# Reordering the prologue of a pipelined attention stage: second token tile earlier, first V projection later, gamma on its own semaphore

## The chip, the cores and the metric

One Trainium2 chip, of which the kernel uses one core. The metric is the device time of one execution in microseconds; the number reported is the median of several executions. Times in the rows below are microseconds from the first instruction of the profiled execution.

## What is computed

A small vision tower over 8 images of 5x128x128. Everything before `_L0_ffn_ref` belongs to the stage that this case is about:

```python
def reference(x, ...):
    tokens = patchify(x)                      # 8 x 256 tokens of 320 features
    h = layernorm(tokens @ W) * gamma         # 256 features      (tokenizer)
    xn = layernorm(h)
    q, k, v = xn @ Wq.T + bq, xn @ Wk.T + bk, xn @ Wv.T + bv       # 16 heads of 16
    cw = exp(einsum(q_c, k) - max)            # 64 slots per head, per sequence position
    norm = cumsum(cw)                         # along the sequence of 8
    k_c, v_c = cumsum(cw * [k, v]) / norm
    sw = softmax(q / (sqrt(16) * exp(beta)) . k_c)
    h = h + (sw . v_c) @ Wo.T + bo
    h = h + ffn(layernorm(h))                 # shared unit and top-2 of 8 experts
    h = h + attn(layernorm(h)) ...            # plain softmax over cosine similarities
    h = h + tanh(layernorm(h) @ Wa @ Wb @ Wc + bias)
```

All arithmetic is float32.

## The kernel before, in words

The 2048 tokens are cut in `NT` = 16 tiles of 128. Four stages follow one another: `attention_stage` (tokenizer and the first attention for all 16 tiles), `shared_stage`, `routed_stage` and `final_stage`. Each is a block in which every engine has a program of its own, and the engines meet only at semaphores.

In `attention_stage` the order of work is written out by hand. Every engine runs `for k in ITER` with k from -3 to 18; one pass of the loop does the steps of several tiles: token product and first norm of tile k+2, projections and logits of tile k+1, scores of tile k, output of tiles k-1 to k-3. The step helpers are named after what they do, and each begins with waits (`ge(engine, semaphore, value)`) on what it needs. The passes k = -2 and k = -1 are the prologue.

The steps of tile t that matter here:

- TensorE (PE): `tok` (line 341, 6 instructions into `pTok`), `x1_transpose` (L212), `project_k` and `project_q` (L231, 8 instructions each), `cw_logits` in two halves (L308), `project_v` (L253, into `pV`, which is the same PSUM area as `pK`), `qk` in two halves (L293), `cw_transpose` (L370), `norms` (L201), and once `out_bias` (L398). Later `scores` (L224), `w_transpose` (L362), `weights_of_values` (L387), `values` (L265).
- VectorE (DVE): `stats0`, `norm0`, `scale0` (statistics of the token product, its normalisation into `h0`, the product with `gamma`, L703), `stats1`, `norm1` (second norm into `x1`, L712), `logit_max`, `logit_shift` (`cwd`), `mask_qk` (`qkm`). After `out_bias` it forms `bos` (L744) and increments `bo_ok`.
- ScalarE (ACT): moves out of PSUM: `move_x1T`, `move_k`, `move_q`, `move_v` (L489), `exp_cw` (`cwT`, L518), `move_cw` (`cw`), `log_norms`, `inverse_norms` (`rn`).
- GpSimd (POOL): `rsqrt` (L565), `add_bias` (needs `bo_ok`, L578), `weigh` (`w`, L571).
- SyncE (SP) and ACT issue the loads at the start; SP then loads the token tiles t = 2 to 15 and large weights, each when `tok_mm` shows that an earlier token product is done.

`x1_transpose(1)` waits for `bo_ok`, since `pX1T` and `pBo` are the same PSUM area. The wait in `tok` for tile 0 is on `tok_in` reaching 32, which both the load of `wtok` and that of `gamma` increment by 16.

Of the kernel before, what the change touches and what calls it, by code (L numbers as in the profile page):

```python
# [13 lines left out]
P = 128  # L14
# [27 lines left out]
def ge(eng, sem, value):  # L42

    if isinstance(value, int) and value <= 0:
        return
    eng.wait_ge(sem, value)
# [12 lines left out]
def attention_stage(nc, ctx, io, keep):  # L59
# [6 lines left out]
    def sem(name):  # L66
        return ctx.enter_context(nc.semaphore(name))
# [3 lines left out]
    gamma = sb("gamma", [P, D])  # L71
# [60 lines left out]
        h2_ok x2_ok w_ok h1b_ok""".split()  # L132
    s = {n: sem("A_" + n) for n in names}
    x_in = [sem("A_x_in0"), sem("A_x_in1")]
    tok_in, proj_in, log_in, out_in = sem("A_tok_in"), sem("A_proj_in"), sem("A_log_in"), sem("A_out_in")
    c_ok, e_in, k_ok, z_ok = sem("A_c_ok"), sem("A_e_in"), sem("A_k_ok"), sem("A_z_ok")
    bo_mm, bo_ok = sem("A_bo_mm"), sem("A_bo_ok")

# [12 lines left out]
    def within(t):  # L151
        return 0 <= t < NT

    with nc.Block() as block:

        @block.sync
        def _(sp):
            sp.dma_start(xt[:, 0], io["x"][0]).then_inc(x_in[0], 16)
            sp.dma_start(wtok[:], io["wtok"]).then_inc(tok_in, 16)
            sp.dma_start(gamma[:], io["gamma"].partition_broadcast(P)).then_inc(tok_in, 16)  # L160
            sp.dma_start(xt[:, 1], io["x"][1]).then_inc(x_in[1], 16)
            sp.dma_start(qc[:], io["qc"]).then_inc(log_in, 16)
            sp.dma_start(mask64[:], io["mask64"]).then_inc(log_in, 16)
            sp.dma_start(mask[:], io["mask"]).then_inc(log_in, 16)
            for a in range(2):
                sp.dma_start(mask_sw[:, HB * a:HB * a + HB], io["mask"][:, swapped(a)]).then_inc(log_in, 16)
            sp.dma_start(wo[:], io["wo"]).then_inc(out_in, 16)
            sp.dma_start(bo[:], io["bo"].partition_broadcast(P)).then_inc(out_in, 16)
            sp.dma_start(wg[:], io["wg"]).then_inc(out_in, 16)
            for t in range(2, NT):  # L170
                ge(sp, s["tok_mm"], t - 1)
                sp.dma_start(xt[:, t % 2], io["x"][t]).then_inc(x_in[t % 2], 16)
                if t == 2:
                    sp.dma_start(keep["rowid"][:], io["rowid"]).then_inc(keep["row_in"], 16)
                if t == 3:
                    sp.dma_start(keep["ws12"][:], io["ws12"]).then_inc(keep["ws_in"], 16)
                if t == 4:
                    sp.dma_start(keep["ws3"][:], io["ws3"]).then_inc(keep["ws_in"], 16)
                if t == 6:
                    for n in ("strict", "ones", "rc"):  # L180
                        sp.dma_start(keep[n][:], io[n]).then_inc(keep["r_in"], 16)
                if t == 5:
                    sp.wait_ge(z_ok, 1)
                    sp.dma_start(keep["xs"].rearrange("(p j) d -> p j d", p=P),
                                 keep["zeros"][:, :].unsqueeze(1).broadcast_to([P, NS, D])).then_inc(keep["xs_zero"], 16)
                    sp.dma_start(keep["tagged"].rearrange("(j p) c -> j (p c)", p=P), io["blank"]).then_inc(keep["tag_fill"], 16)
            sp.wait_ge(keep["ws_in"], 32)

        @block.tensor
        def _(pe):  # L190
# [137 lines left out]
            def tok(t):  # L328
                ge(pe, s["x2T_ok"], t - 3)
                if t == 1:  # L330
                    ge(pe, s["h0_ok"], 1)
                if t == 2:
                    ge(pe, s["h0_ok"], 2)
                if t == 3:
                    ge(pe, s["h0_ok"], 3)

                if t == 0:
                    pe.wait_ge(tok_in, 32)
                ge(pe, x_in[t % 2], (t // 2 + 1) * 16)
                for c in range(KF):  # L340
                    last = mm(pTok, xt[0:FK[c], t % 2, c, :], wtok[0:FK[c], c, :], start=c == 0, stop=c == KF - 1)  # L341
                last.then_inc(s["tok_mm"], 1)
# [58 lines left out]
            for k in ITER:  # L401
                if within(k + 1):
                    x1_transpose(k + 1)
                if within(k - 1):
                    values(k - 1)
                if within(k):
                    scores(k)
                if within(k - 1):
                    o_transpose(k - 1)
                if within(k + 1):  # L410
                    project_k(k + 1)
                    project_q(k + 1)
                    cw_logits(k + 1, 0)
                if within(k - 2):
                    x2_transpose(k - 2)
                if within(k + 1):
                    cw_logits(k + 1, 1)
                    project_v(k + 1)
                    qk(k + 1, 0)
                    qk(k + 1, 1)  # L420
                if within(k + 2):
                    tok(k + 2)
                if within(k - 1):
                    out_project(k - 1)
                if within(k):
                    w_transpose(k)
                if within(k + 1):
                    cw_transpose(k + 1)
                if within(k - 2):
                    router(k - 2)  # L430
                if within(k):
                    weights_of_values(k)
                if within(k + 1):
                    norms(k + 1)
                if k == -1:
                    out_bias()

        @block.scalar
        def _(act):
# [91 lines left out]
            for k in ITER:  # L531
                if within(k - 2):
                    move_oT(k - 2)
                if within(k):
                    move_k(k)
                    move_q(k)
                if within(k - 1):
                    exp_scores(k - 1)
                if within(k - 3):
                    move_x2T(k - 3)  # L540
                if within(k):
                    move_v(k)
                    exp_cw(k)
                if within(k - 1):
                    move_wT(k - 1)
                if within(k):
                    move_cw(k)
                    log_norms(k)
                    inverse_norms(k)
                if within(k + 1):  # L550
                    move_x1T(k + 1)
                if within(k - 3):
                    move_logits(k - 3)

        @block.gpsimd
        def _(pool):
# [28 lines left out]
            for k in ITER:  # L585
                if k == 3:
                    tag_rows()
                if within(k):
                    add_bias(k)
                if within(k + 1):  # L590
                    rsqrt(k + 1, 1, ve1, r1)
                if within(k - 2):
                    rsqrt(k - 2, 2, ve2, r2)
                if within(k):
                    weigh(k)
                if within(k + 2):
                    rsqrt(k + 2, 0, ve0, r0)

        @block.vector
        def _(dve):  # L600
# [89 lines left out]

            def stats0(t):
                ge(dve, s["tok_mm"], t + 1)
                if t == 0:
                    dve.wait_ge(tok_in, 32)
                stats(t, 0, pTok, st0, mv0, ve0)

            def norm0(t):
# [2 lines left out]

            def scale0(t):
                ge(dve, s["h0_ok"], t + 1)
                v.tensor_tensor(h2_all[:, t, :], h0[:], gamma[:], ALU.mult).then_inc(s["h1_ok"], 1)  # L703

            def stats1(t):
# [7 lines left out]
                    .then_inc(s["x1_ok"], 1)  # L713

            for k in ITER:
                if within(k + 1):
                    scale0(k + 1)
                    stats1(k + 1)
                    norm1(k + 1)
                if within(k - 1):  # L720
                    mask_values(k - 1)
                if within(k - 2):
                    stats2(k - 2)
                if within(k - 1):
                    divide(k - 1)
                if within(k - 2):
                    norm2(k - 2)
                if within(k):
                    normalize(k)
                    score_max(k)  # L730
                    score_shift(k)
                if within(k + 1):
                    logit_max(k + 1)
                    logit_shift(k + 1)
                    mask_qk(k + 1)
                if within(k + 2):
                    stats0(k + 2)
                if within(k - 1):
                    residual(k - 1)
                if within(k + 2):  # L740
                    norm0(k + 2)
                if k == -1:
                    dve.wait_ge(bo_mm, 1)
                    v.tensor_tensor(bos[:], pBo, bo[:], ALU.add).then_inc(bo_ok, 1)  # L744
# [931 lines left out]
```

## Time and profile before

| | |
|---|---|
| median of 3 runs | 704.28 us (704.06 to 705.43) |
| the profiled execution: its own time | 712.23 us |
| the profiled execution: its span | 710.4 us |
| mean granted TensorE clock | 0.963 |
| PE busy | 648.2 us (91%) |
| DVE, ACT, POOL busy | 349.9, 294.3, 222.6 us |

The span is the time from the first to the last instruction of the profiled execution. Busy times of an engine are sums over its instructions; an engine that isn't the bound may idle at no cost. In a timeline row the first number is the start, the second the length of the merged instructions, then engine, line, operation, tile written and tiles read, count, and in brackets the idle time of the engine before it and what ended it. "PE" rows are matmuls, "PEld" rows their weight loads, "SPq" and "ACTq" rows DMA issues.

### The profile page before, as it was taken

The numbers are of one execution on the slowest core, as the hardware profiler recorded it, in microseconds if no ns is written. First come the engines' busy times: TensorE is split into PE (matmuls) and PEld (weight loads), VectorE is DVE, ScalarE is ACT, GpSimd is POOL, SyncE is SP. The second block draws the span as 40 slices with busy tenths as digits, with TensorE's granted clock in tenths as the row PEclk, the third lists the DMA queues.
The fourth block names the chain that finished last, engine by engine and source line by source line (L and its number), as shares of the span: only waits on it lengthen the run. The fifth ranks groups of instructions, "written<-read, shape, count | busy, mean of one in ns | idle before, by whom it ended". The sixth has DMA issues, their size and how long they took to land. (4 is left out here: it accounts for less than half of the span.)

```text
span 710.4 us, 17390 instructions
## 1 busy us (share of the span) xinstructions
PE 648.2 (91%) x6429; PEld 490.0 (69%) x6430; DVE 349.9 (49%) x729; ACT 294.3 (41%) x701; POOL 222.6 (31%) x268
## 2 busy tenths in 40 slices
PE   2989899999999999669999999699999999937997
PEld 1657677777777777556777777477777777726885
DVE  2257688888788888536222222122222222218964
ACT  1235555655665665324323232133232232204774
POOL 0023123222222223200777750022222222248931
PEclk9999999999999999959999999899999999987999
DMA  5202800000000000009302430111212111354012
GB/s 173 74 20 73 288 24 23 14 14 13 14 14 13 14 2 3 2 25 405 142 16 60 127 103 15 41 58 59 66 59 66 60 59 66 103 177 135 6 41 75
DMA packets 32446, 48.74 MB, mean 69 GB/s; under 512 B 5328, under 2 KB 28432, under 8 KB 32000
## 3 DMA queue, kind: packets, MB, share of 16 engines
q1 hardware_dynamic: 27136, 37.63, 16.0%
q0 software_dynamic: 4528, 9.39, 4.0%
q8 instruction: 44, 0.72, 0.4%
q10 hardware_dynamic: 720, 0.86, 0.4%
q14 instruction: 18, 0.15, 0.1%
HBM read 29.21 MB, written 18.68 MB: 67 GB/s over the span
## 5 line engine op out<-in xcount | busy, mean ns | idle before, releaser
L1119 POOL DMA_INDIRECT ys<-yo,row_of x39 | 37.4, 958 | 166.9 <-DVE yo L1193 165.3
L571 POOL TENSOR_TENSOR w<-ex,rn 128x1024 f32<-128x1024 f32 x16 | 37.7, 2356 | 109.7 <-ACT ex L500 109.7
L819 DVE TENSOR_TENSOR ro_h<-ro_sil,ps 128x352 f32<-128x352 f32 x39 | 20.3, 521 | 93.3 <-PE ps L779 93.3
L565 POOL TENSOR_TENSOR r<-ve,mhalf 128x1 f32<-128x1 f32 x48 | 26.3, 547 | 121.5 <-DVE ve L625 121.5
L796 PE MATMUL ps<-w_all,ro_hT 128*128 (+1 forms) x234 | 57.2, 380 | 0.7 <-ACT ro_hT L810 0.7
L771 PE MATMUL ps<-w_all,ro_xT 128*128 x156 | 54.6, 473 | 1.1 <-ACT ro_xT L1176 1.1
L779 PE MATMUL ps<-w_all,ro_xT 128*128 x156 | 53.1, 463 | 0.0
L803 ACT ACTIVATE ro_sil<-ps 128x352 f32<-128x352 f32 x39 | 18.1, 463 | 82.9 <-PE ps L771 82.9
L803 ACT ACTIVATE sh_sil<-ps 128x352 f32<-128x352 f32 x32 | 14.8, 463 | 85.5 <-PE ps L771 85.5
L819 DVE TENSOR_TENSOR sh_h<-sh_sil,ps 128x352 f32<-128x352 f32 x32 | 16.7, 521 | 63.6 <-PE ps L779 63.5
L796 PE MATMUL ps<-ws_all,sh_hT 128*128 128x256 f32 (+1 forms) x192 | 46.8, 380 | 0.6 <-ACT sh_hT L810 0.6
L771 PE MATMUL ps<-ws_all,sh_xT 128*128 128x352 f32 x128 | 44.6, 471 | 1.0 <-ACT sh_xT L918 1.0
L796 PEld LDWEIGHTS ps<-w_all,ro_hT 128*128 128x128 f32 (+1 forms) x234 | 41.6, 191 | 5.2 <-issue 1.0
L796 PEld LDWEIGHTS ps<-ws_all,sh_hT 128*128 128x128 f32 (+1 forms) x192 | 36.5, 191 | 10.7 <-ACT sh_hT L810 0.9
L779 PE MATMUL ps<-ws_all,sh_xT 128*128 128x352 f32 x128 | 43.8, 465 | 0.0
L1039 POOL DMA_INDIRECT tagged<-tags,slots x32 | 30.9, 966 | 33.0 <-DVE r_dm L1022 23.6
L341 PE MATMUL ps<-wtok,xt 128*128 128x256 f32 (+1 forms) x96 | 31.0, 447 | 8.2 <-DMA gamma<-in_gamma 8.2
L1193 DVE TENSOR_SCALAR yo<-ps,slot_tags 128x256 f32<-128x256 f32 x39 | 18.9, 484 | 39.8 <-PE ps L796 39.8
L771 PEld LDWEIGHTS ps<-w_all,ro_xT 128*128 128x128 f32 x156 | 28.5, 192 | 14.4 <-issue 4.5
L1045 POOL DMA_INDIRECT xs<-x_all,slots x32 | 30.8, 962 | 9.8 <-issue 9.8
L779 PEld LDWEIGHTS ps<-w_all,ro_xT 128*128 128x128 f32 x156 | 27.1, 194 | 8.9 <-issue 0.8
L523 ACT ACTIVATE wT<-ps 128x1024 f32<-128x1024 f32 x16 | 16.4, 1024 | 38.9 <-PE ps L362 38.9
(195 smaller groups left out, 1413.8 us busy)
## 6 DMA issues: line engine op xcount, KB each, us to landing
w_all<-in_w SPq DMA_DIRECT2D x1, 5632.0 KB, 16.9
xs<-zeros_all SPq DMA_DIRECT2D x1, 4992.0 KB, 18.2
xr<-xs SPq DMA_DIRECT2D x39, 128.0 KB, 2.0
yin<-ys SPq DMA_DIRECT2D x16, 256.0 KB, 3.2
xt<-in_x SPq DMA_DIRECT2D x16, 192.0 KB, 2.3
w_all<-in_w SPq DMA_DIRECT2D x1, 3072.0 KB, 23.8
hb<-h_all SPq DMA_DIRECT2D x16, 128.0 KB, 2.6
hin<-hb SPq DMA_DIRECT2D x8, 256.0 KB, 4.0
```

The source lines that it names most:

```text
L341: last = mm(pTok, xt[0:FK[c], t % 2, c, :], wtok[0:FK[c], c, :], start=c == 0, stop=c == KF - 1)
L565: nc.gpsimd.tensor_tensor(r[:], ve[:], mhalf[:], ALU.pow).then_inc(s[f"r{n}_ok"], 1)
L571: nc.gpsimd.tensor_tensor(w[:, :, :].rearrange("p j c -> p (j c)"), ex[:], rn[:], ALU.mult)\
L771: last = nc.tensor.matmul(u["gate"][par], u["xT"][:, par, c, :], w(c)[0], start=c == 0, stop=c == KD - 1)
L779: last = nc.tensor.matmul(u["up"][par], u["xT"][:, par, c, :], w(c)[1], start=c == 0, stop=c == KD - 1)
L796: last = nc.tensor.matmul(u["y"][par], u["hT"][0:HK[c], c, :], w3(c), start=c == 0, stop=c == KH - 1)
L803: nc.scalar.activation(u["sil"][:, par, :], u["gate"][par], ACT.Silu).then_inc(u["sil_ok"], 1)
L819: nc.vector.tensor_tensor(u["h"][:, par, :], u["sil"][:, par, :], u["up"][par], ALU.mult).then_inc(u["h_ok"], 1)
L1039: nc.gpsimd.indirect_dma_start(out=keep["tagged"], out_offset=bass.IndirectOffsetOnAxis(ap=slots[:, t, n:n + 1], axis=0), in_=tags[:, t, n ...
L1045: nc.gpsimd.indirect_dma_start(out=keep["xs"], out_offset=bass.IndirectOffsetOnAxis(ap=slots[:, t, n:n + 1], axis=0), in_=x2_all[:, t, :], ...
L1119: nc.gpsimd.indirect_dma_start(out=keep["ys"], out_offset=bass.IndirectOffsetOnAxis(ap=row_of[:, k:k + 1], axis=0), in_=yo[:, k % 2, :], i ...
L1193: nc.vector.tensor_scalar(yo[:, k % 2, :], u["y"][k % 2], tags[:, k, 0:1], None, ALU.mult).then_inc(u["y_ok"], 1)
```

## The change

Six edits, all in `attention_stage`:

1. `gamma` gets a semaphore of its own, `gamma_in`. `tok(0)` waits for `tok_in` >= 16 (`wtok` alone); `scale0(0)` waits for `gamma_in`; the wait in `stats0` goes. On SP's queue the load of token tile 1 is issued ahead of that of `gamma`.
2. PE: `tok(1)` moves from behind `qk(0, 1)` in pass k = -1 to directly behind `tok(0)`, that is, ahead of `x1_transpose(0)`.
3. PE: `project_v(0)` moves from between `cw_logits(0, 1)` and `qk(0, 0)` to behind `cw_transpose(0)`.
4. ACT: `move_v(0)` moves behind `exp_cw(0)` and `move_cw(0)`.
5. DVE: `stats0(1)`, `norm0(1)`, `scale0(1)`, `stats1(1)`, `norm1(1)` run directly behind `norm1(0)`; before, the first two ran behind `mask_qk(0)`, the other three at the head of pass k = 0.
6. POOL: in pass k = 0 `rsqrt` for the second norm of tile 1 comes ahead of `add_bias(0)`.

The passes from k = 1 on are the same as before.

```diff
@@ sync
             sp.dma_start(wtok[:], io["wtok"]).then_inc(tok_in, 16)
-            sp.dma_start(gamma[:], io["gamma"].partition_broadcast(P)).then_inc(tok_in, 16)
             sp.dma_start(xt[:, 1], io["x"][1]).then_inc(x_in[1], 16)
+            sp.dma_start(gamma[:], io["gamma"].partition_broadcast(P)).then_inc(gamma_in, 16)
@@ tensor
                 if t == 0:
-                    pe.wait_ge(tok_in, 32)
+                    pe.wait_ge(tok_in, 16)
...
                     cw_logits(k + 1, 1)
-                    project_v(k + 1)
+                    if k != -1:
+                        project_v(k + 1)
                     qk(k + 1, 0)
                     qk(k + 1, 1)
-                if within(k + 2):
+                if within(k + 2) and k != -1:
                     tok(k + 2)
+                if k == -2:
+                    tok(1)
...
                 if within(k + 1):
                     cw_transpose(k + 1)
+                if k == -1:
+                    project_v(0)
@@ scalar
+                if within(k) and k > 0:
+                    move_v(k)
                 if within(k):
-                    move_v(k)
                     exp_cw(k)
...
                     move_cw(k)
+                    if k == 0:
+                        move_v(0)
                     log_norms(k)
@@ gpsimd
-                if within(k):
+                if within(k) and k > 0:
                     add_bias(k)
                 if within(k + 1):
                     rsqrt(k + 1, 1, ve1, r1)
+                if k == 0:
+                    add_bias(0)
@@ vector
             def stats0(t):
                 ge(dve, s["tok_mm"], t + 1)
-                if t == 0:
-                    dve.wait_ge(tok_in, 32)
...
             def scale0(t):
                 ge(dve, s["h0_ok"], t + 1)
+                if t == 0:
+                    dve.wait_ge(gamma_in, 16)
...
-                if within(k + 1):
+                if within(k + 1) and k != 0:
                     scale0(k + 1)
                     stats1(k + 1)
                     norm1(k + 1)
+                if k == -1:
+                    stats0(1)
+                    norm0(1)
+                    scale0(1)
+                    stats1(1)
+                    norm1(1)
...
-                if within(k + 2):
+                if within(k + 2) and k != -1:
                     stats0(k + 2)
                 if within(k - 1):
                     residual(k - 1)
-                if within(k + 2):
+                if within(k + 2) and k != -1:
                     norm0(k + 2)
```

## Rows read from the trace of the kernel before

**Rows 1.** Stretches: busy per engine (count), PE clock, DMA share, GB/s.

```profile
20.00:30.00 10.00, 9.85 (x62) 6.71 (x62) 3.67 (x3) 2.94 (x6) 0.00 (x0) 1.00 0.00 0
90.00:100.00 10.00, 10.00 (x243) 8.46 (x243) 7.99 (x17) 5.76 (x12) 2.58 (x6) 1.00 0.14 39
```

**Rows 2.** Timeline, DMA issues at the start.

```profile
1.20 0.42 SPq L159 DMA_DIRECT2D wtok<-in_wtok  x1
1.66 0.43 SPq L160 DMA_DIRECT2D gamma<-in_gamma  x1
2.13 0.43 SPq L161 DMA_DIRECT2D xt<-in_x  x1
2.64 0.45 ACTq L444 DMA_DIRECT2D wv<-in_wv  x1
```

**Rows 3.** DMA issues of the start: engine, count, KB, us to landing.

```profile
wtok<-in_wtok SPq DMA_DIRECT2D x1, 384.0 KB, 3.6
wv<-in_wv ACTq DMA_DIRECT2D x1, 256.0 KB, 8.8
gamma<-in_gamma SPq DMA_DIRECT2D x1, 128.0 KB, 6.5
```

**Rows 4.** Tile xt, the load of token tile 1 (issued at 2.13) alone.

```profile
DMA to landing us min/median/max: 7.2/7.2/7.2
```

**Rows 5.** Timeline, token product of tile 0 to its x1 transposition.

```profile
8.18 3.22 PE L341 MATMUL ps<-wtok,xt 128*128 128x256 f32 x6 [8.18 <-DMA gamma<-in_gamma]
...
13.02 0.54 DVE L699 TENSOR_SCALAR h<-ps,mv,r 128x256 f32<-128x256 f32 x1 [0.74 <-POOL r L565]
13.60 0.42 DVE L703 TENSOR_TENSOR h_all<-h,gamma 128x256 f32<-128x256 f32 x1
...
16.02 0.69 PE L212 MATMUL ps<-ident,x 128*128 128x128 f32 x2 [4.62 <-DVE x L712]
```

**Rows 6.** Timeline, tile 0 from its logits to the bias product.

```profile
20.89 2.52 PE L308 MATMUL ps<-kT,qc 32*128 32x128 f32 x16
...
23.34 2.07 PE L253 MATMUL ps<-wv,x1T 128*128 128x256 f32 x4
...
25.35 2.35 PE L293 MATMUL ps<-qz,kT 32*64 32x128 f32 x32
...
25.98 1.06 ACT L518 ACTIVATE cwT<-cwd 128x1024 f32<-128x1024 f32 x1
...
27.63 3.22 PE L341 MATMUL ps<-wtok,xt 128*128 128x256 f32 x6
...
30.78 1.97 PE L370 MATMUL ps<-ident,cwT 128*128 128x128 f32 x8
...
33.87 2.07 PE L201 MATMUL ps<-cw,mask 128*128 128x512 f32 x2 [1.11 <-ACT cw L529]
...
37.44 1.92 PE L398 MATMUL ps<-wo,bvr 128*128 128x256 f32 x4
```

**Rows 7.** Timeline, from the bias product to the pass k = 0.

```profile
39.39 0.42 DVE L744 TENSOR_TENSOR bos<-ps,bo 128x256 f32<-128x256 f32 x1 [6.46 <-PE ps L398]
...
42.14 0.44 PE L212 MATMUL ps<-ident,x 128*128 128x128 f32 x2 [2.79 <-DVE x L712]
...
44.31 1.22 DVE L653 TENSOR_TENSOR sc<-ps,rn 128x1024 f32<-128x1024 f32 x1 [2.23 <-PE ps L224]
```

**Rows 8.** Stretches (columns as in group 1) of pass k = 0.

```profile
42.00:46.00 4.00, 3.86 (x74) 3.58 (x75) 1.74 (x3) 0.38 (x1) 0.00 (x0) 0.61 0.01 4
46.00:50.00 4.00, 3.93 (x42) 3.12 (x44) 3.28 (x4) 3.33 (x8) 0.22 (x1) 0.97 0.01 4
```

**Rows 9.** Timeline of pass k = 0: weighing, token product, transposition of w.

```profile
49.78 2.36 POOL L571 TENSOR_TENSOR w<-ex,rn 128x1024 f32<-128x1024 f32 x1 [8.15 <-ACT ex L500]
...
50.99 1.76 PE L341 MATMUL ps<-wtok,xt 128*128 128x256 f32 x6
...
52.67 1.09 PE L362 MATMUL ps<-ident,w 128*128 128x128 f32 x8
```

**Rows 10.** Timeline, the one long stop of PE in pass k = 2.

```profile
78.84 0.69 PE L224 MATMUL ps<-cw,qkm 64*64 64x64 f32 x32 [2.10 <-issue]
```

**Rows 11.** DMA issues on the page: the fill of xs, issued at 69.24.

```profile
xs<-zeros_all SPq DMA_DIRECT2D x1, 4992.0 KB, 18.2
```

More of the change, by code:

```diff
@@ L134, in attention_stage @@
     x_in = [sem("A_x_in0"), sem("A_x_in1")]
-    tok_in, proj_in, log_in, out_in = sem("A_tok_in"), sem("A_proj_in"), sem("A_log_in"), sem("A_out_in")
+    gamma_in, tok_in, proj_in, log_in, out_in = sem("A_gamma_in"), sem("A_tok_in"), sem("A_proj_in"), sem("A_log_in"), sem("A_out_in")
     c_ok, e_in, k_ok, z_ok = sem("A_c_ok"), sem("A_e_in"), sem("A_k_ok"), sem("A_z_ok")
```

## The prediction, made before the changed kernel ran

> **What bounds the kernel now.** I read three views, in this order. The stretches of ten microseconds come first: from pass k = 0 on PE is busy 10.0 of 10 us (90 to 100 stands for the other stretches of the loop up to 290), with DVE at 8.0 and no other engine close [rows 1]. So the loop is PE's, and whatever its first pass starts earlier stays earlier: nothing later in the stage refers to an absolute time, and the next stages start when this one ends. The second view is the timeline of the first 45 us, where PE is not the bound but a chain through all engines is. Its idle stretches are: 8.18 us before the first matmul, ended by the load of `gamma`, 4.62 us before `x1_transpose(0)` [rows 5], about 1.1 us before `norms(0)` [rows 6], and 2.79 us before `x1_transpose(1)` [rows 7]. From 20 to 30 PE is busy 9.85 of 10 [rows 1], but with work in an order that the chain does not want. The third view is the granted clock. The record says 1.00 until 42, which the durations contradict: six instructions of `tok` take 3.22 us at 8.18 [rows 5] and at 27.63 [rows 6], but 1.76 us at 50.99 [rows 9]. Until 39.36 PE ran at the lower level, 1.2 GHz. The two transpositions at 42.14 take 0.44 us [rows 7] against 0.69 at 16.02 [rows 5], so behind the dense `norms` and `out_bias` the clock had risen to 2.4 GHz; then, after the idle 2.79 us, it shows 0.61 over 42 to 46 and 0.97 over 46 to 50 [rows 8]. A mean of 0.61 is (1 - 0.61) / 0.5 x 4 = 3.1 us at half clock, and 0.97 another 0.25: 3.4 us in all, which cost 3.4 x 0.5 = 1.7 us of dense PE time.
>
> **The change part by part.** I follow one chain to the start of `x1_transpose(1)`, at 42.14 before [rows 7].
>
> (a) *gamma on its own semaphore.* `wtok` was issued at 1.20 [rows 2] and landed 3.6 us later [rows 3], at 4.8; `gamma` at 1.66 and 6.5 us later, at 8.16, which is the first matmul's 8.18. The first matmul can start at 4.83: -3.35 us. All that hangs on it moves along: `norm0(0)` ends at 13.56 - 3.35 = 10.21 [rows 5]. `scale0(0)` needs `gamma` then, at 10.25. `gamma` now takes token tile 1's place in the queue, which landed 2.13 + 7.2 = 9.3 [rows 2, 4]: 0.9 us of cover. Bounds: 0, if it lands by 10.25, to +1.2, if it lands as late as the start's slowest row that I read, `wv` at 2.64 + 8.8 = 11.4 [rows 2, 3]; I take 0, since its row in that slot is 9.3. `x1_transpose(0)` also needs `wv`: 11.4 against 12.7, covered.
>
> (b) *tok(1) ahead of x1_transpose(0).* It waits for `h0` of tile 0 (10.21) and for its tile (landed by 9.3, now issued one slot earlier), so it runs from 10.26 to 13.45 with its 3.2 us. `x1_transpose(0)` would be ready at 16.02 - 3.35 = 12.67 [rows 5] and now waits for PE: +0.78. What is queued behind it on PE is the whole prologue, so this counts in full. It starts at 13.45, 2.57 earlier than before.
>
> (c) *project_v(0) and tok(1) out of the way of cw_transpose(0).* Before, PE did `cw_logits`, `project_v`, `qk`, `tok(1)` back to back, and `cw_transpose(0)` started at 30.78, although its input `cwT` was there at 25.98 + 1.06 = 27.04 [rows 6]. That input depends on `cw_logits`, then DVE and ACT, none of them moved: it is now there at 27.04 - 2.57 = 24.47. PE ends `qk` at 20.8 + 2.4 = 23.2, so the wait for `cwT` is what is late next, and `cw_transpose(0)` starts at 24.5: 6.26 earlier than before, that is 3.7 from this part. ACT's `move_v(0)` no longer stands in front of `exp_cw(0)`; it took its 0.4 us while DVE worked, so it was worth nothing.
>
> (d) *project_v(0) behind cw_transpose(0).* Before, PE idled 1.11 us there for `move_cw` [rows 6]. `project_v` takes 2.07 us, of which that idle hides 1.1: +0.97. From `cw_transpose` (24.5, 1.97 us long) it runs 26.5 to 28.57; `norms(0)` starts at 28.57 against 33.87. From there to the end of `out_bias` is 39.36 - 33.87 = 5.49 us as before [rows 6], so that ends at 34.06. `move_v(0)` stands ahead of `log_norms(0)` on ACT, but `norms` takes 3.6 us, which hides its 0.4.
>
> (e) *Norms of tile 1 early.* Before, `bos` (39.39, 0.42 us) was followed by `scale0(1)`, `stats1(1)`, POOL's `rsqrt`, `norm1(1)`, and PE got `x1` at 42.14, 2.78 us behind `out_bias` [rows 6, 7]. Now that work lies at about 13.5 to 18 us, where DVE waits for the logits until 23.46 - 2.57 = 20.9: hidden with 2.9 us to spare, and it would cost 1:1 beyond that. Behind `out_bias` there is `bos` alone, 0.03 + 0.42 + 0.05: `x1_transpose(1)` at 34.56, -2.3 from this part. POOL's `rsqrt` ahead of `add_bias(0)` is what makes this possible; its `add_bias` is needed only a pass later, so costs nothing. SP's loads behind `tok_mm` (tile 3 and 1408 KB of weights) start at 13.5 in place of 31; between 20 and 30 the trace shows no traffic at all [rows 1], so they disturb nobody.
>
> Sum: -3.35 + 0.78 - 3.7 + 0.97 - 2.3 = -7.6 us.
>
> (f) *The clock in pass k = 0.* PE now has dense matmuls without a stop from 26.5 to 34.06 (`project_v`, `norms`, `out_bias`), then 0.5 us of idle in place of 2.79. The rise came after such work before, the fall after the 2.79 us of idle. I take the full clock for pass k = 0: up to -1.7. But POOL's `w` becomes the next limit: it was ready at 49.78 + 2.36 = 52.14, and PE came for it at 52.67 [rows 9]. `w` hangs on the end of `scores` by 7.9 us (44.26 to 52.14, the first from `sc` at 44.31 [rows 7]); PE needed 8.5 from there, of which about 1.0 was due to the half clock, so PE would now wait 0.4. That leaves -1.3. Bounds: +0 if the clock still falls, -2.5 if it rises already ahead of `out_bias`, whose 1.92 us would shrink by some 0.8.
>
> Total -8.9. In the terms of the profiled execution 712.23 - 8.9 = 703.3 (span 701.5). It is 8 us above the median of the runs, and I have no row for the difference; the chain saved here is made of waits and instructions that every run has, so I take the same microseconds off the median: 704.28 - 8.9 = 695.4.
>
> By the Trainium skill (page "DMA: Bandwidth & Descriptors", section "Anatomy of one DMA"), whose fit is for transfers issued by GpSimd, a transfer takes 2.0 us plus its bytes over 436 GB/s; estimated by that page, `gamma` would take 2.3 us and land before `wtok`, and part (a) would be worth nothing. The trace disagrees: 6.5 us for `gamma` [rows 3], and PE released by it.
>
> **The rivals.** *A, the gate of the first product stays.* If not `gamma` but something that lands at the same time held PE (`wtok` late for some of its engines, the start of the queues), part (a) falls: -8.9 + 3.35 = -5.5, 698.8 us. For it: the release is inferred. Against it: `gamma`'s landing and the matmul agree to 0.02 us.
>
> *B, a cover is too thin, or the clock falls again.* `gamma` at 11.4 gives +1.2, of which the 0.78 of part (b) absorbs most; the clock down through pass k = 0 gives +1.3. Together some +1.7 to +2.5: 697.1 to 697.9.
>
> *C, the loop takes the gain back.* If pass 1 or 2 waited for something that did not move, the time would be 704.3. PE at 10.0 of 10 speaks against it [rows 1].
>
> *D, slower.* The one long stop of PE in the loop is 2.10 us at 78.84, put down to nothing but issue [rows 10], amid the fill of `xs` that runs for 18.2 us from 69.24 [rows 11]. If PE there waits for its own code behind that transfer, a shifted meeting could hold it until the transfer ends at 87.4: 8.6 us more, with another 1.7 for the clock that falls meanwhile: 704.28 - 8.9 + 10.3 = 705.7. It turns the sign from 8.9 us of extra wait on. Against it: the fill hangs on `tok(3)`, so both move together.
>
> **How the numbers follow.** Forecast 0.80 at 695.4; B 0.08 at 697.5; A 0.07 at 698.8; C 0.03 at 704.3; D 0.02 at 705.7. Lower end: the further -1.2 of (f), and 1.7 for the clock behind the stop at 78.84 should it fall less: 692.5. Upper end: A with 0.4 of scatter: 699.2. A difference under 0.2% (1.4 us) can't be told from none: faster 0.95, same 0.03, slower 0.02.
>
> **What the profile after would show.** First matmul at 4.8, released by `wtok`; `tok(1)` from 10.3 and `x1_transpose(0)` straight behind it at 13.5; `cw_transpose(0)` at 24.5 released by `cwT`; `norms(0)` straight behind `project_v(0)`; `x1_transpose(1)` at 34.6 released by `bos`; no half clock in pass k = 0, and `w_transpose(0)` at about 43.8 waiting shortly for POOL. It is wrong if the first matmul stays at 8.2, if `scale0(0)` waits for `gamma`, if the clock shows 0.5 at 35 to 40, or if the distance from `w_transpose(0)` to the end of the stage grows.

## The result and the profile after

The changed kernel took 701.36 us (median of 20 runs, 700.33 to 704.43) against 705.61 us of the kernel before measured beside it; the ratio is 0.9929 with an interval of 0.9903 to 0.9954. By the ratio that is 5.0 us faster (3.2 to 6.8); the medians differ by 4.25. The forecast was 8.9 us faster, and the measured median lies outside the forecast range of 692.5 to 699.2. The direction was right, the size was not.

Executions of the kernel before fall in two groups, most between 703 and 709 us and 23 of 112 between 711.7 and 714.6 (two more took 721 and 1643 us), and the profiled one of the prediction (712.23 us) belongs to the second; none of the 32 executions of the changed kernel was above 704.43, and the ratios compare mean times without those executions that lie more than 1.5% above the fastest of their kernel.

The page of the changed kernel, its span and the busy times of its engines:

```profile
span 700.3 us, 17390 instructions
PE 642.9 (92%) x6429; PEld 486.1 (69%) x6430; DVE 350.0 (50%) x729; ACT 294.2 (42%) x701; POOL 222.5 (32%) x268
```

The busy time of DVE, ACT and POOL is that of before to 0.1 us, since no work was removed; PE's is 5.3 us less for the same 6429 instructions, so some of them ran at a higher clock. The timeline of the changed kernel, PE and the one row of DVE that waits for `gamma`:

```profile
4.64 3.22 PE L341 MATMUL ps<-wtok,xt 128*128 128x256 f32 x6 [4.64 <-DMA wtok<-in_wtok]
...
10.07 3.22 PE L341 MATMUL ps<-wtok,xt 128*128 128x256 f32 x6 [2.22 <-DVE h L707]
10.27 0.43 DVE L713 TENSOR_TENSOR h_all<-h,gamma 128x256 f32<-128x256 f32 x1 [0.25 <-DMA gamma<-in_gamma]
...
13.23 0.69 PE L212 MATMUL ps<-ident,x 128*128 128x128 f32 x2
...
17.71 1.49 PE L308 MATMUL ps<-kT,qc 32*128 32x128 f32 x16
19.53 1.57 PE L293 MATMUL ps<-qz,kT 32*64 32x128 f32 x32 [0.33 <-ACT qz L487]
22.88 1.97 PE L370 MATMUL ps<-ident,cwT 128*128 128x128 f32 x8 [1.78 <-ACT cwT L523]
...
24.64 1.91 PE L253 MATMUL ps<-wv,x1T 128*128 128x256 f32 x4
...
26.35 1.59 PE L201 MATMUL ps<-cw,mask 128*128 128x512 f32 x2
...
30.26 0.41 PE L212 MATMUL ps<-ident,x 128*128 128x128 f32 x2 [0.61 <-DVE bos L760]
...
39.24 1.07 PE L362 MATMUL ps<-ident,w 128*128 128x128 f32 x8
...
65.09 1.13 PE L224 MATMUL ps<-cw,qkm 64*64 64x64 f32 x32 [2.12 <-issue]
```

These answer to [rows 5 to 7, 9, 10]. The first product starts 3.54 us earlier, `x1_transpose(0)` 2.79, `cw_transpose(0)` 7.90, `x1_transpose(1)` 11.88, `w_transpose(0)` 13.43 earlier; the span ends only 10.1 earlier, and the medians differ by less again. PE now waits 1.78 us for `cwT`. The stretches of the changed kernel around that wait (PE busy and count, granted clock, DMA share, GB/s):

```profile
20.00:21.00 1.00, 0.92 (x24) 0.82 0.00 0
21.00:22.00 1.00, 0.10 (x4) 0.50 0.00 0
...
27.00:28.00 1.00, 1.00 (x3) 0.76 0.00 0
```

The granted clock was high until about 20.6 us, 1.2 GHz from there to 27.5, and high again. It fell while `qk` was still running (19.53 to 21.10), half a microsecond before the wait for `cwT` began. So `cw_transpose(0)` at 1.97 us and `project_v(0)` at 1.91 ran at the lower level in the new kernel, in an execution in which `cw_logits` ahead of them had run at the higher one.

### The profile page after: what moved, and what is told of

The parts are those of the page before. It is cut to its first block and busy times, and to the rows that moved or that the text cites. A ratio compares the mean times of both kernels' runs of the same rounds, so it can differ in the third digit from the quotient of the medians.

```text
span 700.3 us, 17390 instructions
## 1 busy us (share of the span) xinstructions
PE 642.9 (92%) x6429; PEld 486.1 (69%) x6430; DVE 350.0 (50%) x729; ACT 294.2 (42%) x701; POOL 222.5 (32%) x268
## 6 DMA issues: line engine op xcount, KB each, us to landing
xs<-zeros_all SPq DMA_DIRECT2D x1, 4992.0 KB, 18.3
```

## A second profile of the kernel before

**before_again**: no edit.

> The kernel before, unchanged, to get a second profile of it. Theory 1 (the profile of before on which the prediction rested is not like most executions: it lasted 712 us against a median of 704): this profile lasts about 704 us and has x1_transpose(1) earlier than 42.1, because TensorE's clock is high in part of the prologue, or has less of the later losses. Theory 2 (the profiles are alike and something later takes the gain back): the span is again about 710 and the prologue the same, x1_transpose(1) at 42.1. Ratio to before: 1.000 in either.

Measured: 705.62 us, ratio 0.9994 (0.9959 to 1.0029); this profile lasted 706.15 us, span 704.3, so it is of the larger group. Its timeline, PE and the ACT row that makes `cwT`:

```profile
7.66 3.22 PE L341 MATMUL ps<-wtok,xt 128*128 128x256 f32 x6 [7.66 <-DMA gamma<-in_gamma]
15.51 0.69 PE L212 MATMUL ps<-ident,x 128*128 128x128 f32 x2 [4.62 <-DVE x L712]
...
18.54 1.58 PE L231 MATMUL ps<-x1T,wq 128*128 128x128 f32 x8
...
21.48 1.13 PE L253 MATMUL ps<-wv,x1T 128*128 128x256 f32 x4
...
23.89 1.76 PE L341 MATMUL ps<-wtok,xt 128*128 128x256 f32 x6
24.11 1.06 ACT L518 ACTIVATE cwT<-cwd 128x1024 f32<-128x1024 f32 x1 [1.08 <-DVE cwd L687]
25.57 1.09 PE L370 MATMUL ps<-ident,cwT 128*128 128x128 f32 x8
...
33.41 0.69 PE L212 MATMUL ps<-ident,x 128*128 128x128 f32 x2 [2.79 <-DVE x L712]
...
43.80 1.09 PE L362 MATMUL ps<-ident,w 128*128 128x128 f32 x8
```

Here the clock rose during `project_q` (1.58 us, against 2.07 for `project_k`), so that `project_v` takes 1.13 us and `tok(1)` 1.76, against 2.07 and 3.22 in [rows 6]. From the first product to `x1_transpose(1)` it is 25.75 us, against 33.96 in the profile of the prediction. And the wait that the reordering was to remove hardly exists: `cwT` is there at 25.17 and `cw_transpose(0)` starts at 25.57, 0.4 us later, not 3.7. Theory 1 holds.

**after_again**: the changed kernel, no edit.

> The changed kernel, unchanged, for a second profile beside the first. Expected 701 us, ratio 0.994. Theory 1 (phase of the clock differs between executions): first matmul again at 4.6, x1_transpose(1) between 30 and 35 as the clock has it, and the start of the routed stage (first matmul on xr) moves by some us against the first profile. Theory 2: the same times as in the first profile to 0.3 us, with the wait of 5.75 us ahead of the first xr transposition again.

Measured: 701.36 us, ratio 0.9929 (0.9896 to 0.9961), span of the profile 699.0. First product at 4.59, `x1_transpose(1)` at 31.00, `w_transpose(0)` at 39.98. The routed stage's first transposition waited 4.04 us in place of 5.75. That wait differs as much between the two profiles of before (4.02 and 5.44), so it is scatter between executions, not something that the change brings.

The start times in the four profiles:

| | before (712) | before_again | after | after_again |
|---|---|---|---|---|
| `tok(0)` | 8.18 | 7.66 | 4.64 | 4.59 |
| `cw_transpose(0)` | 30.78 | 25.57 | 22.88 | 23.32 |
| `x1_transpose(1)` | 42.14 | 33.41 | 30.26 | 31.00 |
| `w_transpose(0)` | 52.67 | 43.80 | 39.24 | 39.98 |
| `w_transpose(15)` | 300.92 | 292.32 | 287.42 | 287.93 |
| span | 710.4 | 704.3 | 700.3 | 699.0 |

Between like profiles, before_again and after_again, 5.3 us of span split up so: start -3.07, from there to `x1_transpose(1)` 25.75 to 26.41, +0.66, pass k = 0 10.39 to 8.98, -1.41; the remaining -1.5 lies in the loop and in waits of the later stages (the routed stage's wait alone is 1.40 shorter).

## The parts alone

**gamma_only**: edit 1 alone.

```diff
-                    pe.wait_ge(tok_in, 32)
+                    pe.wait_ge(tok_in, 16)
...
-            sp.dma_start(gamma[:], io["gamma"].partition_broadcast(P)).then_inc(tok_in, 16)
             sp.dma_start(xt[:, 1], io["x"][1]).then_inc(x_in[1], 16)
+            sp.dma_start(gamma[:], io["gamma"].partition_broadcast(P)).then_inc(gamma_in, 16)
```

> Edit 1 alone: gamma on its own semaphore and one slot later in the queue. The prediction's part (a): the first matmul at 4.8 and the whole prologue 3.3 us earlier, so about 701 us, ratio 0.995. The rival (the early start only moves the prologue to another place against the clock's rises and falls): the first matmul at 4.8 all the same, but the time within 1 us of before.

Measured: 700.85 us, ratio 0.9931 (0.9888 to 0.9973), as expected. Its timeline:

```profile
5.03 3.22 PE L341 MATMUL ps<-wtok,xt 128*128 128x256 f32 x6 [5.03 <-DMA wtok<-in_wtok]
...
23.34 1.09 PE L370 MATMUL ps<-ident,cwT 128*128 128x128 f32 x8
...
31.18 0.44 PE L212 MATMUL ps<-ident,x 128*128 128x128 f32 x2 [2.79 <-DVE x L712]
...
41.68 1.09 PE L362 MATMUL ps<-ident,w 128*128 128x128 f32 x8
```

In the median, edit 1 alone gives what the whole change gives. The prologue moves as a block; `x1_transpose(1)` is reached at 31.18, nearly as early as in the changed kernel (30.26 and 31.00), although project_v and tok(1) stand in the old order. What it keeps is the second group: 4 of its 12 executions took 709.6 to 711.0 us. By the mean of all executions, these included, edit 1 alone is 2.3 us faster than the kernel before measured beside it (703.8 against 706.0), and the changed kernel of after_again 4.6 (701.4).

**no_gamma**: edits 2 to 6, `gamma` still on `tok_in`.

```diff
                 if k == -2:
                     tok(1)
...
                 if t == 0:
-                    pe.wait_ge(tok_in, 16)
+                    pe.wait_ge(tok_in, 32)
```

> The change without edit 1: tok(1), the norms of tile 1 and project_v(0) moved, gamma still on tok_in. By the prediction's sum 0.78 - 3.7 + 0.97 - 2.3 - 1.3 = -5.6 us: 698.8, ratio 0.992. If the parts of the change are worth only half of what the profile of before showed, as the whole was: about -2 to -3 us, ratio 0.996.

Measured: 704.81 us, ratio 0.9991 (0.9962 to 1.0019), no execution above 706.87. No difference can be told for the reordering without edit 1, less even than the second expectation; its mean is 1.2 us below that of the kernel before (704.9 against 706.0), which has the second group in it. Its timeline shows why the usual execution gains nothing:

```profile
8.20 3.22 PE L341 MATMUL ps<-wtok,xt 128*128 128x256 f32 x6 [8.20 <-DMA gamma<-in_gamma]
...
26.73 1.97 PE L370 MATMUL ps<-ident,cwT 128*128 128x128 f32 x8 [1.94 <-ACT cwT L523]
...
34.27 0.41 PE L212 MATMUL ps<-ident,x 128*128 128x128 f32 x2 [0.61 <-DVE bos L760]
```

From the first product to `x1_transpose(1)` it is 26.07 us, against 25.75 in before_again. The 2.2 us saved behind `out_bias` are given back: PE stands 1.94 us for `cwT`, and `cw_transpose` takes 1.97 us in place of 1.09.

**norms_only**: edits 2, 5 and 6 alone (the kernel of no_gamma with `project_v(0)` and `move_v(0)` back in their places).

```diff
-                if within(k + 2):
+                if within(k + 2) and k != -1:
                     tok(k + 2)
+                if k == -2:
+                    tok(1)
```

> Edits 2, 5 and 6 alone: tok(1) and the norms of tile 1 early, gamma and project_v(0) where they were. Gains: 2.2 us of waiting behind out_bias and 1.4 us from a clock that no longer falls in pass k = 0. Losses: 0.8 us in front of x1_transpose(0), 1.5 us since tok(1) runs at half clock ahead of the rise in place of at the full clock behind it (no path, if the queue had room), and PE idle for cwT about 1.3 us, behind which norms(0) runs partly at half clock: 1 to 1.7 us. Expected 703.5 to 704.5, within 1 us of the kernel before. If edits 3 and 4 are what spoils the reordering: 701.

Measured: 706.04 us, ratio 0.9975 (0.9936 to 1.0014), highest 707.55: no difference that can be told, as expected within the interval. Two rows of its timeline:

```profile
27.07 1.09 PE L370 MATMUL ps<-ident,cwT 128*128 128x128 f32 x8 [1.26 <-ACT cwT L520]
29.28 2.07 PE L201 MATMUL ps<-cw,mask 128*128 128x512 f32 x2 [1.11 <-ACT cw L531]
```

The profile has 26.52 us to `x1_transpose(1)`. The granted clock fell at 28.2 us, behind the idle 1.26 us and at the start of the idle 1.11, and `norms` and `out_bias` ran at the lower level.

**projv_only**: edits 3 and 4 alone.

```diff
-                    project_v(k + 1)
+                    if k != -1:
+                        project_v(k + 1)
...
                     cw_transpose(k + 1)
+                if k == -1:
+                    project_v(0)
```

> Edits 3 and 4 alone: project_v(0) and move_v(0) behind cw_transpose(0), tok(1) where it was. In the second profile of the kernel before, cwT was ready at 25.17 and cw_transpose(0) started at 25.57, so moving 1.1 us of project_v out of the way there can give 0.4 us at most, and behind cw_transpose it fills the 1.1 us that PE idled for cw. Theory from that: within 0.5 us of the kernel before (704.6). By the price of the prediction (2.07 us of project_v taken out of a queue that was 3.7 us late): 1.0 to 2 us faster.

Measured: 707.18 us, ratio 1.0023 (0.9986 to 1.006). The move gains nothing, and two of its 12 executions took 711.3 us, as the second group does. The profile shows something that none of the theories had:

```profile
22.68 1.41 PE L293 MATMUL ps<-qz,kT 32*64 32x128 f32 x32 [0.33 <-ACT qz L485]
24.02 3.22 PE L341 MATMUL ps<-wtok,xt 128*128 128x256 f32 x6
27.17 1.97 PE L370 MATMUL ps<-ident,cwT 128*128 128x128 f32 x8
```

`cw_logits` (1.49 us) and `qk` (1.41) had run at the higher clock, and PE was idle for no more than 0.33 us, yet `tok(1)` behind them took 3.22 us. In before_again, with `project_v` between the two, it took 1.76.

**no_projv**: edits 1, 2, 5 and 6; `project_v(0)` and `move_v(0)` in their old places.

```diff
                     cw_logits(k + 1, 1)
-                    if k != -1:
-                        project_v(k + 1)
+                    project_v(k + 1)
...
-                if k == -1:
-                    project_v(0)
```

> The change without edits 3 and 4: project_v(0) stays ahead of qk(0, 0), tok(1) and the norms of tile 1 are early. Theory of the uncovered wait: PE idles about 1 us for cwT in place of 2; if the clock stays up, cw_transpose and norms run at full clock, and the chain is 2 us shorter than in the changed kernel: 699.5. If the clock still falls: project_v is then out of the idle before norms but 1.1 us of it in the way nowhere, so 700.5 to 701.4. The prediction's part (d) charges the move with +0.97 and part (c) credits part of 3.7; by it this kernel starts norms(0) 1.0 us earlier than the changed one.

Measured: 700.12 us, ratio 0.9924 (0.9887 to 0.9962), not to be told from the changed kernel. In its profile the clock stayed up through `qk` and `cw_transpose(0)` and fell in the idle time before `norms(0)`:

```profile
23.50 1.09 PE L370 MATMUL ps<-ident,cwT 128*128 128x128 f32 x8 [1.26 <-ACT cwT L520]
25.70 2.07 PE L201 MATMUL ps<-cw,mask 128*128 128x512 f32 x2 [1.11 <-ACT cw L531]
27.57 1.68 PE L201 MATMUL ps<-cw,mask_sw 128*128 128x512 f32 x2
```

`norms(0)` starts at 25.70 against 26.35 and 26.79 in the two profiles of the changed kernel, but takes longer, so 26.13 us to `x1_transpose(1)` in place of 25.62 and 26.41.

## Taking the idle away

**fill_gap**: the changed kernel with three matmuls on a tile of zeros, result unused, in PE's wait for `cwT`.

```diff
+            def fill(n, out=ps[:, 768:1024]):
+                for _ in range(n):
+                    mm(out, keep["zeros"][:, 0:P], keep["zeros"][:], start=True, stop=True)
...
+                if k == -1:
+                    fill(3)
                 if within(k + 1):
                     cw_transpose(k + 1)
```

> The changed kernel with three extra matmuls on a tile of zeros (128x256, result unused) between qk(0, 1) and cw_transpose(0), where PE idles 2 us for cwT. Theory (the early tok(1) left this wait uncovered, and TensorE's clock falls because of it, so cw_transpose, project_v and norms run at half clock): the granted clock no longer shows 0.50 at 22 to 28, cw_transpose(0) takes 1.1 in place of 1.97 us, the distance from the first matmul to x1_transpose(1) shrinks from 26 to about 23, the time from 701.4 to about 698.5, ratio 0.990. Rival (the clock falls there for another reason): same distance, 701.4 us or more.

Measured: 699.16 us, ratio 0.9909 (0.9872 to 0.9946). In its profile the granted clock doesn't fall between its first rise at about 19 us (`cw_logits` still took 1.90 us) and 40 us:

```profile
21.22 1.56 PE L403 MATMUL ps<-zeros_all 128*128 128x256 f32 x6
23.62 1.09 PE L370 MATMUL ps<-ident,cwT 128*128 128x128 f32 x8 [0.84 <-ACT cwT L530]
...
25.82 1.13 PE L201 MATMUL ps<-cw,mask 128*128 128x512 f32 x2 [0.25 <-ACT cw L541]
...
29.28 0.41 PE L212 MATMUL ps<-ident,x 128*128 128x128 f32 x2 [0.61 <-DVE bos L767]
```

More work on PE, and `x1_transpose(1)` comes 1.0 to 1.7 us earlier than in the changed kernel: 24.68 us behind the first product. In this profile the clock was the loss. The filling is not the only difference, though. By the durations the clock had risen at about 19 us, against about 17.3 and 18.3 in the two profiles of the changed kernel, whose `cw_logits` took 1.49 and 1.58 us; and in the first of these it fell before the place where the filling stands. In time the two kernels can't be told apart, as their ratios' intervals overlap.

**fill_all**: as fill_gap, with `fill(3)` ahead of `tok(0)` and `fill(2)` ahead of `tok(1)`.

```diff
+            fill(3)
             for k in ITER:
...
                 if k == -2:
+                    fill(2)
                     tok(1)
```

> As the one before, with three such matmuls ahead of the first product and two ahead of tok(1), so that PE is busy from 1.3 us on. Theory: the clock is up before 19 us as well, tok(1), x1_transpose(0), project_k and project_q run at the full clock; the chain to x1_transpose(1) shortens by another 2 to 4 us: about 695.5, ratio 0.986. Rival: extra work in front of tok(0) delays it by as much as it gives.

Measured: 699.63 us, ratio 0.9906 (0.9874 to 0.9938): 0.5 us more in the median than fill_gap, not the further 3 us less, although its `x1_transpose(1)` comes at 28.61, 0.7 us earlier. Two rows of its timeline:

```profile
4.70 1.76 PE L341 MATMUL ps<-wtok,xt 128*128 128x256 f32 x6 [0.58 <-DMA wtok<-in_wtok]
...
12.44 0.69 PE L212 MATMUL ps<-ident,x 128*128 128x128 f32 x2 [1.97 <-DVE x L731]
```

`tok(0)` took 1.76 us, so the clock was up at 4.7. But `scale0(0)` then waited 1.35 us for `gamma`, which landed 7.8 us after its issue at 2.13; PE stood idle for `x1` and the clock fell (0.50 over 12 to 16 us). So where the first product runs at the full clock, `gamma` is the next limit of the start.

**gamma_fill**: edit 1 alone, with `fill(4)` behind `out_bias`, in the idle 2.79 us.

```diff
                 if k == -1:
                     out_bias()
+                    fill(4, Y[:, 0:256])
```

> Edit 1 alone, with four matmuls on zeros behind out_bias, where PE idles 2.79 us for x1 of tile 1. Theory (the clock falls in pass k = 0 because of this idle): no 0.50 at 32 to 36, x1_transpose(1) to w_transpose(0) takes 9.0 in place of 10.5 us, the time falls by 1.4 against edit 1 alone: 699.4. Rival (the fall would come anyway, or POOL's w is the limit there): 10.5 or 10 us, same time as edit 1 alone.

Two rows of its timeline:

```profile
27.38 1.89 PE L403 MATMUL ps<-zeros_all 128*128 128x256 f32 x8
30.33 0.44 PE L212 MATMUL ps<-ident,x 128*128 128x128 f32 x2 [1.06 <-DVE x L718]
```

The mechanism is as expected: clock 1.00 throughout, 9.00 us from `x1_transpose(1)` to `w_transpose(0)` in place of 10.50. The time is not: 701.15 us, ratio 0.9938 (0.9905 to 0.9971), no faster than edit 1 alone. The profile's span is 697.6 against 698.7; with six executions the median says nothing about 1.4 us, and the run is inconclusive there.

**fill_more**: `fill(3)` ahead of `tok(0)`, `fill(4)` ahead of and `fill(3)` behind `tok(1)`, `fill(4)` ahead of `cw_transpose(0)`.

```diff
+            fill(3)
             for k in ITER:
...
                 if k == -2:
+                    fill(4)
                     tok(1)
+                    fill(3)
...
+                if k == -1:
+                    fill(4)
                 if within(k + 1):
                     cw_transpose(k + 1)
```

> The changed kernel with matmuls on zeros in each of PE's waits of the prologue: three ahead of tok(0), four ahead of tok(1), three behind tok(1), four ahead of cw_transpose(0). Theory: with no wait left uncovered the clock stays up from the first rise on, project_k and project_q at 1.06 us in place of 2.07, and the distance from the first product to x1_transpose(1) goes from 23.9 (with fewer of them) to about 21.5: 697, ratio 0.989. Rival: matmuls ahead of tok(1) and x1_transpose(0) that run at half clock take 1.07 us each and delay what is real: no better than 699.2.

Measured: 698.45 us, ratio 0.9877 (0.9823 to 0.9932). `project_k` and `project_q` ran at the full clock (1.16 and 1.06 us), but the matmuls on zeros in front of `tok(1)` came mostly at half clock and held it up (10.74 against 10.07), and the clock fell once more in the stretch 20 to 22 although PE had no idle time behind `qk`, as its timeline shows:

```profile
19.72 3.17 PE L403 MATMUL ps<-zeros_all 128*128 128x256 f32 x8
22.68 1.59 PE L370 MATMUL ps<-ident,cwT 128*128 128x128 f32 x8
```

24.26 us to `x1_transpose(1)`, not 21.5.

**tok2_gap**: the changed kernel with real work in the wait.

```diff
+                if k == -1:
+                    tok(2)
...
-                if within(k + 2) and k != -1:
+                if within(k + 2) and k not in (-1, 0):
                     tok(k + 2)
```

> The changed kernel with real work in the wait for cwT: the token product of tile 2 moves from pass k = 0 to between tok(1)'s pass and cw_transpose(0), ahead of cw_transpose(0). It takes 1.76 us at the full clock and covers most of the 2.0 us. Theory: the clock stays up as with the matmuls on zeros, x1_transpose(1) 1.7 us earlier than in the changed kernel; in pass k = 0 the product is missing but PE then waits for w of tile 0, so no more than that: 699.2, ratio 0.991. Rival: the idle only moves to pass k = 0, and the clock falls there: 700.5 to 701.4.

Measured: 700.98 us, ratio 0.9921 (0.9882 to 0.996): no gain. Two rows of its timeline:

```profile
19.64 1.44 PE L293 MATMUL ps<-qz,kT 32*64 32x128 f32 x32 [0.33 <-ACT qz L489]
21.00 3.23 PE L341 MATMUL ps<-wtok,xt 128*128 128x256 f32 x6
```

PE had no idle time between `qk` and `tok(2)`, and all the same `tok(2)` took 3.23 us; the stretch 22 to 24 shows 0.50. In pass k = 0 PE then waited 1.66 us for `w`, as POOL's limit says. `x1_transpose(1)` came 26.42 us behind the first product.

**What takes the clock down.** Six of the eight profiles with `project_v(0)` moved behind `cw_transpose(0)` show it fall in the last half microsecond of `qk` or at most 0.6 us behind it. In five of these PE had been idle for no more than 0.33 us (the first of the changed kernel, no_gamma, projv_only, fill_more, tok2_gap); only in after_again did it fall inside the wait for `cwT`, 0.4 us into it. It stayed up in fill_gap and fill_all. The last two runs put `project_v(0)` back.

**fill_projv**: edits 1, 2, 5 and 6, `fill(2)` ahead of and behind `cw_transpose(0)`.

```diff
+                if k == -1:
+                    fill(2)
                 if within(k + 1):
                     cw_transpose(k + 1)
+                if k == -1:
+                    fill(2)
```

> The change without edits 3 and 4 (project_v(0) back between cw_logits and qk), with two matmuls on zeros ahead of cw_transpose(0) and two behind it, in its idle stretches of 1.26 and 1.11 us. Theory (with project_v there the granted clock is still up at the end of qk; only the two idle stretches then bring it down): no 0.50 before x1_transpose(1), norms(0) 2.0 us in place of 3.75, x1_transpose(1) at 29.0 in place of 30.7, time 698.3, ratio 0.990. Rival (the clock falls behind cw_logits and qk whatever stands there, as it did in the kernel with more filling): 0.50 between 21 and 26, time 700 or more.

**tok2_projv**: the same order, `tok(2)` ahead of `cw_transpose(0)` as in tok2_gap, nothing on zeros.

```diff
+                if k == -1:
+                    tok(2)
                 if within(k + 1):
                     cw_transpose(k + 1)
```

> The same order with real work in the wait: tok(2) ahead of cw_transpose(0) in place of pass k = 0, project_v(0) between cw_logits and qk, nothing on zeros. With project_v where it was, tok(2) should run at the full clock in 1.76 us (it took 3.22 in the kernel where project_v was moved away), cw_transpose(0) at 23.9, norms(0) at the full clock: x1_transpose(1) at 29.4 to 29.9, time 699. If tok(2) takes 3.2 us again, edit 3 is not what takes the clock down there, and the time is 701.

fill_projv took 697.59 us, ratio 0.988 (0.984 to 0.9921), the shortest median of all. Its timeline:

```profile
22.64 1.13 PE L403 MATMUL ps<-zeros_all 128*128 128x256 f32 x4
23.97 1.09 PE L370 MATMUL ps<-ident,cwT 128*128 128x128 f32 x8 [0.20 <-ACT cwT L529]
...
29.63 0.41 PE L212 MATMUL ps<-ident,x 128*128 128x128 f32 x2 [0.61 <-DVE bos L763]
```

24.72 us to `x1_transpose(1)`, 1.4 less than without the filling (no_projv), and no stretch below 1.00 up to 44 us; the clock rose at about 19.5 us, during `cw_logits` (1.96 us). The profiled execution was the slowest of the six (700.79 us), and its span is 699.0 against 699.2 for no_projv: at `w_transpose(15)` it was still 1.35 us ahead (286.45 against 287.80), which the later stages took back. tok2_projv, in the same views:

```profile
21.30 1.76 PE L341 MATMUL ps<-wtok,xt 128*128 128x256 f32 x6
...
28.65 0.41 PE L212 MATMUL ps<-ident,x 128*128 128x128 f32 x2 [0.61 <-DVE bos L756]
...
37.62 1.94 PE L362 MATMUL ps<-ident,w 128*128 128x128 f32 x8 [1.66 <-POOL w L575]
```

`tok(2)` took 1.76 us where it had taken 3.23, and in this profile `x1_transpose(1)` came 24.11 us behind the first product. But the idle 1.66 us in pass k = 0 then brought the clock down (`w_transpose` 1.94 us). Its median is 704.6 us, ratio 0.9967 (0.9928 to 1.0007), not the 699 expected, with six executions from 699.3 to 703.1 and six from 706.1 to 708.2, and the profile is of the first six: the order does not hold the clock reliably, and what the others look like was not seen.

In all seven profiles with `project_v(0)` between `cw_logits` and `qk` and a clock that had risen before, it was still up when `cw_transpose(0)` ended, whereas six of eight without it had lost it by then. That it is this product that holds the clock agrees with all fifteen and with the pair tok2_gap and tok2_projv, but it is not shown: the pair is one profile of each kernel, half of tok2_projv's executions lie in a group that was not profiled, without `project_v` PE also idles 0.33 us ahead of `qk`, and the moment at which the clock had risen differs from profile to profile. Why `cw_logits` and `qk` alone don't hold it is open.

## Why the prediction was wrong in size

**The start (part a)** held: the first product at 4.6 in place of 7.7 to 8.2, released by `wtok`, 3.1 to 3.5 us; -3.35 was forecast. Its cover was thinner than priced: `gamma` landed not at 9.3 but at 9.9 and 10.1, and `scale0(0)` waited for it 0.25 us in one of two profiles, one of the prediction's own signs of being wrong. So rival A was wrong. The estimate of 2.3 us for `gamma` by the Trainium skill ("DMA: Bandwidth & Descriptors", "Anatomy of one DMA"), by which part (a) would have been worth nothing, does not hold for this start: 7.8 and 8.0 us were measured.

**Tok(1) first (b)** held: `x1_transpose(0)` directly behind it, at 13.2 (13.45 forecast).

**Room for cw_transpose(0) (c)** is the term that was mis-sized: 3.7 us. It was read from an execution in which PE was at half clock until 39.4 us and so 3.7 us late for `cwT`; in before_again it was 0.4 us late. The new order turned this into an idle wait of 1.8 to 2.0 us, which I had named as what is late next, but charged with nothing.

**Project_v behind it (d)** was priced at +0.97, always at half clock. It had no term for the clock falling ahead of it: in both profiles of the changed kernel `cw_transpose`, `project_v` and a part of `norms` ran at 1.2 GHz. By the rows, 1.97 for 1.09 and 1.91 for 1.13 are 1.7 us, and `norms` with another 0.5 to 0.8 makes 2.2 to 2.4. How much of this is due to the move is open: with `project_v` back in its place (no_projv) the clock fell later, but `norms` alone lost 1.6 us (3.39 in place of 1.82 us from `norms(0)` to `out_bias`), and the times can't be told apart. Rival B had the fall of the clock, but in pass k = 0 and at 1.3 us.

**Norms early (e)** held: 0.61 us of idle behind `out_bias` in place of 2.79, and DVE's work was hidden. **Pass k = 0 (f)** held: 8.98 in place of 10.39 us, 1.4 against 1.3 forecast, with PE released by POOL's `w`.

**The failed step** is the sentence that joined these to the median: "the chain saved here is made of waits and instructions that every run has, so I take the same microseconds off the median". They were not. Of the 8 us between the profiled execution and the median, noted and left unexplained, the profiles account for as much by the clock in the prologue: from first product to `x1_transpose(1)` 33.96 against 25.75 us, one profile of each group. For an execution like the profiled one the sum was even too small: `w_transpose(0)` came 13.4 us earlier. For the usual one -4.2 us of (b) to (e) came to between -0.1 and +0.7. The order does remove the second group: no execution of the 44 with all of edits 2 to 6 (the changed kernel and no_gamma) was above 707, nor one of norms_only above 707.55, while edit 1 alone and edits 3 and 4 alone kept it. That is a gain of the slowest fifth, which a median doesn't show; it was not forecast.

The Trainium skill ("TensorE: Matmul & The Clock Gate", section "What's actually happening") says that the number of slow matmuls at the start differs between runs of one kernel; the two profiles of before agree, with the first full-rate instructions at 19 to 20 us in one and behind 39 us in the other. Rivals C and D did not occur: the loop took 248.0 to 248.5 us from `w_transpose(0)` to `w_transpose(15)` in either kernel, and the one long stop was 2.12 and 2.10 us in the two profiles of the changed kernel.

## What to carry to other kernels

When the profiled execution is longer than the median by about as much as the expected gain, find out what it did differently before pricing anything from its waits; a queue that was late because TensorE ran at half clock in one execution may not be late in the usual one. A reordering that leaves TensorE waiting for the same chain as before saves nothing. Look at the clock's fall as well, and at what stands before it: here it mostly fell before the idle stretch or with hardly any idle time, and real work put into the wait (tok2_gap) ran at half clock. Splitting a semaphore so that the first product waits only for its own operands was the whole gain of the median here; the reordering took away the slow second group.

## What was not expected of the hardware

The granted clock fell with PE busy: `tok(1)` in projv_only and `tok(2)` in tok2_gap, directly behind `qk`, took 3.22 and 3.23 us where 1.76 is the full rate, and in the changed kernel's first profile it fell inside `qk` itself. Extra matmuls on zeros in a wait shortened the prologue in the profiles: 24.68 and 24.72 us to `x1_transpose(1)` against 25.62 to 26.41 without. The medians point the same way (699.16 and 697.59 us against 701.36 and 700.12), but the intervals of each pair overlap, so a faster kernel is not shown. And `gamma` took 6.8 to 8.0 us from issue to landing in the later slot, 6.0 to 7.1 in the earlier, although tile 1 and `gamma` together are the same bytes.
